# A graph kernel on one Trainium2 core: the edge weights move from the one-hot to the gathered rows

## The diff under test

ScalarE multiplies the 128 features of every gathered row by the row's weight, in place, five activations to a piece, in its step g and ahead of its share of `own` and `node`. VectorE makes the plain one-hots of a piece in one comparison of 128 x 640, one piece ahead (three OHW buffers), and does the multiplication by the attention values (`gates`) as the last thing in step g, once ScalarE's scaling is done. Two additions of 128 x 512, one in `own` and one in `node`, go to GpSimd, which runs them five steps behind its gathers.

```diff
+AHEAD = 5
 # GpSimd
-            for g in range(NGA):
-                gath0(g)
+            def own(j, o):
+                if o == 7:
+                    waitn(e, f"d_in{j % 2}", 16 * (j // 2 + 1) + (16 if j == NP - 1 else 0))
+                    e.tensor_tensor(X0[j % 2], X0[j % 2], bc2(ofb[:, :]), ALU.add).then_inc(S("d_of"), 1)
+            def node(p, o):
+                if o == 13:
+                    waitn(e, "b_nm", 2 * (p + 1))
+                    e.tensor_tensor(X1[p % 2], XN, bc2(bbt[:, :]), ALU.add).then_inc(S("b_xb"), 1)
+            for g in range(E_END + AHEAD):
+                if g < NGA:
+                    gath0(g)
+                for j, o in owned(g - AHEAD):
+                    own(j, o)
+                for p, o in dense(g - AHEAD, AT_B):
+                    node(p, o)
 # ScalarE, at the end of edge0(g)
+                waitn(e, f"e_g{g % 6}", 16 * (g // 6 + 1))
+                for s in range(PIECE):
+                    v = GB[g % 6][:, s, :]
+                    a = e.activation(v[:, 0:128], v[:, 0:128], ACT.Copy, scale=v[:, FW + 1:FW + 2])
+                a.then_inc(S("e_sw"), 1)
 # TensorE, edge0(g)
                 waitn(e, "e_oh", g + 1)
+                waitn(e, "e_u", g + 1)
-                    ... OHW[g % 2] ...
+                    ... OHW[g % 3] ...
 # VectorE
+            def onehot(g):
+                waitn(e, f"e_g{g % 6}", 16 * (g // 6 + 1))
+                waitn(e, "e_d", g - 2)
+                waitn(e, "e_it", t + 1)
+                e.tensor_tensor(OHW[g % 3], IT[t % 4].unsqueeze(1).to_broadcast(b5), GB[g % 6][:, :, FW].unsqueeze(2).to_broadcast(b5),
+                                ALU.is_equal).then_inc(S("e_oh"), 1)
+            def gates(g):
+                waitn(e, "e_sw", g + 1)
+                waitn(e, "e_d", g - 1)
+                v = GB[g % 6]
+                e.tensor_tensor(UW[g % 2]..., v[:, :, 0:128]..., v[:, :, 128:FW]..., ALU.mult).then_inc(S("e_u"), 1)
             def edge0(g):
-                e.tensor_tensor(UW[g % 2]..., v[:, :, 0:128]..., v[:, :, 128:FW]..., ALU.mult).then_inc(S("e_u"), 1)
-                for s in range(PIECE):
-                    o = e.tensor_scalar(OHW[g % 2][:, s, :], IT[t % 4], v[:, s, FW:FW + 1], v[:, s, FW + 1:FW + 2], ALU.is_equal, ALU.mult)
-                o.then_inc(S("e_oh"), 1)
+                if g + 1 < NGA:
+                    onehot(g + 1)
             for g in range(E_END):
                 if g < NGA:
                     edge0(g)
                 for j, o in owned(g):
                     own(j, o)
                 for p, o in dense(g, AT_B):
                     node(p, o)
+                if g < NGA:
+                    gates(g)
```

More of the change, by code:

```diff
@@ L425, in gnn @@
         UW.append(take(PIECE, 128))
-        OHW = [take(PIECE, 128) for _ in range(2)]
+        OHW = [take(PIECE, 128) for _ in range(3)]
         IT = [take(128) for _ in range(4)]
@@ L742, in gath0 @@
                                      in_offset=bass.IndirectOffsetOnAxis(ap=TI[:, t, i:i + 1], axis=1)).then_inc(S(f"e_g{g % 6}"), 16)
-            for g in range(NGA):
-                gath0(g)
+            def own(j, o):
[6 more added lines that the diff above has]
+                    e.tensor_tensor(X1[p % 2], XN, bc2(bbt[:, :]), ALU.add).then_inc(S("b_xb"), 1)
+            e.wait_ge(S("w2"), 32)
+            for g in range(E_END + AHEAD):
[5 more added lines that the diff above has]
+                    node(p, o)
             stored_own(e)
@@ L1205, in edge0 @@
                 waitn(e, "e_oh", g + 1)
+                waitn(e, "e_u", g + 1)
                 for s in range(PIECE):
                     first, end = (i == s == 0), (i == NQ - 1 and s == PIECE - 1)
-                    e.matmul(AC(p)[:, h, 0:128], OHW[g % 2][:, s, :], GB[g % 6][:, s, 0:128], start=first, stop=False)
-                    m = e.matmul(AC(p)[:, h, 128:256], OHW[g % 2][:, s, :], UW[g % 2][:, s, :], start=False, stop=end)
+                    e.matmul(AC(p)[:, h, 0:128], OHW[g % 3][:, s, :], GB[g % 6][:, s, 0:128], start=first, stop=False)
+                    m = e.matmul(AC(p)[:, h, 128:256], OHW[g % 3][:, s, :], UW[g % 2][:, s, :], start=False, stop=end)
                 m.then_inc(S("e_d"), 1)
@@ L1578, in _ @@
             regs = [e.alloc_register(f"dvt{k}") for k in range(4)]
+            def onehot(g):
+                t = g // NQ
+                b5 = [128, PIECE, 128]
+                waitn(e, f"e_g{g % 6}", 16 * (g // 6 + 1))
[7 more added lines that the diff above has]
+                v = GB[g % 6]
+                e.tensor_tensor(UW[g % 2].rearrange("p s (h d) -> p s h d", h=4), v[:, :, 0:128].rearrange("p s (h d) -> p s h d", h=4),
+                                v[:, :, 128:FW].unsqueeze(3).to_broadcast([128, PIECE, 4, 32]), ALU.mult).then_inc(S("e_u"), 1)
             def edge0(g):
@@ L1583, in edge0 @@
                     index(t + LOOK)
[L1584 to L1589, removed]
-                for s in range(PIECE):
-                    o = e.tensor_scalar(OHW[g % 2][:, s, :], IT[t % 4], v[:, s, FW:FW + 1], v[:, s, FW + 1:FW + 2], ALU.is_equal, ALU.mult)
-                o.then_inc(S("e_oh"), 1)
+                if g + 1 < NGA:
+                    onehot(g + 1)
+            onehot(0)
             def own(j, o):
@@ L1622, in own @@
                 if o == 9:
-                    waitn(e, f"d_in{j % 2}", 16 * (j // 2 + 1) + (16 if j == NP - 1 else 0))
-                    e.tensor_tensor(X0[j % 2], X0[j % 2], bc2(ofb[:, :]), ALU.add).then_inc(S("d_of"), 1)
                     waitn(e, "d_z", j + 1)
@@ L1687, in node @@
                     e.scalar_tensor_tensor(sb2(p, 104, 2), mv[:, :, 0], -1.0, sb2(p, 102, 2), ALU.mult, ALU.mult).then_inc(S("b_rn"), 1)
[L1688 to L1691, removed]
             for g in range(E_END):
```

## The program it belongs to

```python
feat = relu(einsum('nd,ohdk->ohnk', x, W) + b)       # 2 orders, 4 heads of 32
att_s = leaky(sum(feat[0] * att[:DH])); att_n = leaky(sum(feat[1] * att[DH:]))
edge_w = (att_s[:, src] + att_n[:, dst]) * edge_weight
agg = segment_sum(edge_w[..., None] * feat[1][:, dst], src)
out = concat(headnorm(feat[0]), headnorm(agg)) * scale + offset
x = layernorm(x + out)
# layer two: messages relu([x[src], x[dst]] @ W_msg + b), summed per node, update, two layernorms
```

## Baseline

| | us |
|---|---|
| median of 3 runs | 4746.43 (4741.29 to 4747.37) |
| profiled execution | 4749.37 |
| its span in the trace | 4747.7 |
| PE / DVE / ACT / POOL busy | 4035.5 / 3745.0 / 2250.4 / 2660.6 |
| 1500 to 1800 us: PE / DVE / ACT / POOL busy | 290.1 / 287.8 / 52.8 / 126.1 |

### Its profile

One profiled execution on the slowest core, in us unless ns is written; L12 is line 12 of the kernel. 1 busy time (PEld: TensorE's weight loads), 2 busy tenths in 40 slices (PEclk: granted clock), 3 DMA queues, 4 the chain that ended last, 5 costly groups with the idle time before them and its releaser, 6 DMA issues.

```text
span 4747.7 us, 90452 instructions
## 1 busy us (share of the span) xinstructions
PE 4035.5 (85%) x29127; PEld 3383.9 (71%) x29127; DVE 3745.0 (79%) x9096; ACT 2250.4 (47%) x5260; POOL 2660.6 (56%) x2914
## 2 busy tenths in 40 slices
PE   3888888887999999999999788888888888888886
PEld 3777788886888888888887566666666666666665
DVE  7766676775999999999997577777777777777776
ACT  3555566665111111111111566666666666666664
POOL 3533344444444444444442677777777777777775
PEclk9999999999999999999999899999999999999998
DMA  4444333333555555555554555565555555555555
GB/s 125 148 151 138 137 131 129 129 130 141 155 160 158 158 159 159 159 161 158 163 160 122 155 173 173 169 175 174 175 176 170 175 174 174 175 174 171 173 174 123
DMA packets 374985, 746.08 MB, mean 157 GB/s; under 512 B 59379, under 2 KB 214845, under 8 KB 374489
## 3 DMA queue, kind: packets, MB, share of 16 engines
q0 software_dynamic: 113952, 357.63, 26.7%
q1 hardware_dynamic: 260569, 382.64, 24.3%
HBM read 548.22 MB, written 193.43 MB: 156 GB/s over the span
## 4 chain that ended last, share of the span: by engine, by line
POOL 31%; PE 25%; DVE 23%; issue 15%; ACT 4%; DMA 2%; DVEq 0%; ACTq 0%; SPq 0%; POOLq 0%
POOL arena L755 31%; DVE scr L1591 11%; PE ps L1061 9%; ACT scr L901 3%; DVE scr L1587 2%; PE ps L1191 2%; PE ps L1109 2%; PE ps L1208 2%; DVE arena L1587 2%; PE ps L1128 2%; PE ps L1086 2%; PE ps L1209 2%; PE ps L1051 1%; DMA arena<-d_p,tabs 1%; PE ps L1067 1%
## 5 line engine op out<-in xcount | busy, mean ns | idle before, releaser
L755 POOL DMA_INDIRECT arena<-d_p,tabs x1628 | 1583.3, 973 | 548.8 <-issue 491.8
L1231 PE MATMUL ps<-arena 128*128 128x256 f32 x3256 | 887.1, 402 | 215.4 <-DVE big L1724 210.3
L1242 PE MATMUL ps<-big,scr 128*128 x3256 | 822.3, 389 | 159.9 <-DVE arena L1734 148.9
L1231 PEld LDWEIGHTS ps<-arena 128*128 128x128 f32 x3256 | 592.5, 195 | 468.5 <-DVE big L1724 237.6
L741 POOL DMA_INDIRECT arena<-d_m,scr x392 | 436.8, 1114 | 810.8 <-PE ps L1209 767.8
L1724 DVE SCALAR_TENSOR_TENSOR big<-big,tabs,ps 128x256 f32 x1628 | 773.0, 475 | 92.2 <-DVE big L1724 82.9
L1208 PE MATMUL ps<-arena,scr 128*128 128x128 f32 x3920 | 795.7, 285 | 57.7 <-DVE scr L1591 52.6
L1734 DVE TENSOR_TENSOR arena<-arena,ps 128x512 f32<-128x512 f32 x814 | 521.8, 682 | 400.4 <-DMA arena<-d_p,tabs 380.8
L1242 PEld LDWEIGHTS ps<-big,scr 128*128 128x128 f32 x3256 | 611.5, 192 | 302.5 <-issue 220.4
L1019 ACT ACTIVATE arena<-arena 128x1024 f32<-128x1024 f32 x407 | 430.2, 1057 | 745.2 <-DVE arena L1734 744.3
L1208 PEld LDWEIGHTS ps<-arena,scr 128*128 128x128 f32 x3920 | 594.2, 191 | 97.3 <-DVE scr L1591 71.1
(11 more groups left out here) (275 smaller groups left out, 6031.5 us busy)
## 6 DMA issues: line engine op xcount, KB each, us to landing
arena<-d_loc SPq DMA_DIRECT2D x407, 256.0 KB, 3.7
d_m<-arena SPq DMA_DIRECT2D x108, 603.0 KB
d_m<-arena SPq DMA_DIRECT2D x108, 469.0 KB, 2.8
arena<-d_p,tabs POOLq DMA_INDIRECT x1628, 3.4
arena<-in_xT_dram SPq DMA_DIRECT2D x96, 256.0 KB, 3.6
d_xp<-arena SPq DMA_DIRECT2D x49, 256.0 KB, 2.7
arena<-d_xp SPq DMA_DIRECT2D x49, 256.0 KB, 3.2
d_x<-arena SPq DMA_DIRECT2D x49, 256.0 KB, 2.1
```

The costliest lines, as they stand in the source:

```text
L755: e.indirect_dma_start(out=G1[j % 8][:, k, :], out_offset=None, in_=d_p, in_offset=bass.IndirectOffsetOnAxis(ap=tabS[:, j, k:k + 1], axis= ...
L1231: m = e.matmul(turn(H, AB)[:, k * 256:k * 256 + 256], OH1[(j - 2) % 4][:, 2 * h + k, :], G1[(j - 2) % 8][:, 2 * h + k, :], start=True, sto ...
L1242: m = e.matmul(turn(H, QB)[:, k * 256:k * 256 + 256], OT1[j % 2][:, 2 * h + k, :], big[:, ts[2 * h + k] + 1, :], start=True, stop=True)
```

## Timing with the edit

Slower: a run takes 2.9% more time than it did.

The changed kernel takes 4883.59 us (median of 8 runs, 4877.26 to 4886.99) against 4743.38 us before (8 runs, 4739.40 to 4747.37). The ratio is 1.0294, with a 95% interval of 1.0283 to 1.0305: 140 us slower. The prediction said 4790 us.

What follows compares the result with a forecast made beforehand. TensorE, waiting behind ScalarE, was taken as the bound: 27.1 us own work plus 3.0 us waits gives 30.1 us per eight pieces against 28.92; 1.1 us x 47 pairs, about 50 us slower, predicted 4790 us, range 4715 to 4835.

Steps and rivals of the forecast that it cites:

- ScalarE's order: Edge stage: ScalarE scales the next piece behind an eviction waiting for TensorE; TensorE waits about 0.9 us per light step.
- The price of that order: Edge stage, eight pieces: four TensorE waits total 3.0 us, period 30.1 against 28.92 us, kernel about 50 us slower.
- a wait of 0.95 us: Edge stage: second of four TensorE waits per eight pieces, listed as 0.55, 0.95, 0.7 and 0.8 us.
- The step that failed: Edge stage, VectorE: the two additions leave it, saving 0.68 us each; no cost on GpSimd was stated.
- VectorE's relief: Edge stage: VectorE loses about 8 us of work in eight pieces and is no longer the limit.
- 27.1 us: Edge stage: TensorE's own work in eight pieces, 8 x 2.23 for pieces plus about 9.3 for dense work and indices.
- that case: Edge stage: scalings run further ahead, TensorE alone sets the pace, kernel about 4665 us; chance of any faster result 0.21.
- The comparison's own price: Edge stage, VectorE: one comparison costs what the 128x640 multiplication costs, 0.82 us.

## Looking back

### Why the prediction had the direction right and the size wrong

The forecast was 4790 us, 47 us slower; measured was 4883.59, 140 us slower, outside the range of 4715 to 4835 us.

- **The main cause of the loss, and forecast: ScalarE's order.** In each step ScalarE first scales the rows of piece g, and then empties PSUM, for which it waits until TensorE has done the dense matmuls of step g - 1. The scaling of the next piece (1.56 us) and the multiplication on VectorE (0.82 us) come behind that, and TensorE's light steps (2.23 us, edge matmuls alone) are too short to hide them. With the scaling done one piece ahead and nothing else changed, the kernel took 4683.29 us: 200 us less than the change, and faster than the kernel before (ratio 0.9873, interval 0.9857 to 0.9890). No other single edit to the change made it faster than before.
- **The price of that order was forecast nearly right for eight pieces, and in part by luck for the kernel.** The prediction put the waits at 3.0 us in eight pieces, a period of 30.1 us, about 50 us slower (30.1 - 28.92 is 1.18, which it took as 1.1; unrounded its sum gives 55). With the two additions on GpSimd cut from 128x512 to 128x8, and the order left as it was, the period was 30.41 us and the kernel took 4804.52 us against 4751.78 before, 53 us more. But the edge stage alone, from first to last gather, grew by 68 us (1402.0 to 1470.2), and what follows it shrank by 15 (2172.9 to 2157.4), which was not forecast and stays unexplained. Which steps wait was only partly right: a wait of 0.95 us was named in one light step and shorter ones in the others, where the trace of that kernel has 0.72, 0.67, 0.36, 0.35 and 0.15 us.
- **The step that failed: the additions.** The prediction took the two additions as work that leaves VectorE (0.68 us each) and gave them no price on GpSimd. There they took 1.28 us each, and a VectorE instruction beside them was held for about as long: the comparison took 2.17 us instead of 0.82. The late comparison pushed back the multiplication, which the change had put at the end of the step behind 1.9 us of dense work, and TensorE idled 1.70 us. The length of the additions alone, with their place and what they wait for kept, cost 83 us (the ratio to the kernel before fell from 1.0294 to 1.0118, interval 1.0101 to 1.0135), nearly all of the 93 us by which the forecast of 4790 us missed; putting them back on VectorE gained 62 (4821.34 us). The kernel before with nothing but these additions moved took 58 us longer. The row that should have warned was in the trace before: five one-hots took 2.60 us beside a GpSimd instruction of 1.57, and 1.36 elsewhere.
- **A part of that price came through TensorE's clock, which the prediction did not consider.** Behind the stall of 1.70 us the granted clock of the changed kernel fell to its lower level (0.50, 1.2 GHz) for 3.4 us in 16 of 43 periods, and these took 33.0 us instead of 31.4: 26 us in all. Between 1260 and 2490 us it did not fall once in the kernel before, nor with the additions cut to 8 columns, with them back on VectorE, with the multiplication earlier, or with the scaling one piece ahead. With the kernel before and only the additions moved, TensorE idled 1.56 us in each period and the clock stayed up, so what decides it is open.
- **The two causes are not simply added.** The additions cost 62 to 83 us while ScalarE's order stands. With the scaling one piece ahead no cost shows: 4683.29 us with them on GpSimd, 4696.27 on VectorE, and edge stages of 1351.8 and 1348.2 us. So a sum of separate prices misses the repair: from the waits that ScalarE ends, scaling ahead was expected to reach 4775 us, and it reached 4683.29.
- **VectorE's relief was real and bought little alone.** It was idle for 27% of the window from 1500 to 1800 us (219.1 of 300 us busy) where it had been idle for 4%. Once TensorE sets the pace, 27.1 us were forecast for eight pieces from the distances between matmuls, and with the scaling one piece ahead 27.61 were measured. The time named for that case, 4665 us, was 18 us off.
- **The comparison's own price was right**: 0.82 us where nothing stood beside it.

What the Trainium skill states bears on the failed step. Its page SBUF — State Buffer, "Who interferes with whom", says that a VectorE instruction in a two-port mode and a GpSimd instruction exclude each other from a shared pair of ports for the whole instruction, and that one with two SBUF inputs contends with a GpSimd instruction that reads SBUF. The traces agree: 2.17 us against 0.82 for a comparison with two SBUF inputs, and 0.41 to 0.42, unchanged, for reductions and a multiplication with a PSUM operand beside the same addition, in the kernel with the scaling one piece ahead. The same section of the Trainium skill gives the pair to whichever was issued first; by the records the comparison of 2.17 us began 0.18 us before the addition (1711.56 and 1711.74) and was still the one held, so which of the two is held has to be read from the trace. The Trainium skill's page GPSIMD Engine Reference, "Key points", calls VectorE about twice as fast for elementwise work; here it was 1.28 us against 0.68.

### What to carry to other kernels

When work moves to an engine that also empties PSUM, write down what that engine waits for directly in front of the new work; if it waits for the consumer, do the new work one round ahead. When work moves to GpSimd, count it twice: on GpSimd, and as a hold on the VectorE instruction that falls beside it, and look whether anything critical is queued behind that one. An engine that is 96% busy is worth relieving only when the next chain (here ScalarE, VectorE, TensorE) is shorter than the period. And read more than one period of a steady stage: the one read here in detail was 31.39 us, with the clock at 1.00 behind its longest stall, and every second or third one was 1.6 us longer.

### What the runs showed of the hardware

- The hold goes both ways. GpSimd's mask (an instruction of 108x512 in fp16), a median of 1572 ns before, has one of 1908 ns after, and took 2.89 us at 1705.46 in the kernel after, beside VectorE's multiplication and comparison.
- Even a very small VectorE instruction is held: one of 128x8 took 1.25 us (at 1704.29 in the kernel after) while a GpSimd addition of 1.28 us ran, and 0.25 us before the change.
- An addition of 128x8 on GpSimd took 0.21 us in one place and 0.67 in another, against 1.28 for 128x512.
- TensorE's granted clock, over 1200 to 2500 us, was 0.98 in the kernel after, and 1.00 before and with the scaling ahead. In the kernel after, from 1260 to 2600 us, it fell to 0.50 for 3.4 us at a time, each time just behind a stall of 1.7 us, and matmul pairs came 0.43 us apart instead of 0.22. After the same stall at 1716.57 it stayed at 1.00 (window 1707.5 to 1731 us), so the same wait does not always bring the fall.
